# Graph network of four layers on one core: active rows moved between edges by a list for each partition and predicated copies, in place of ranks and a landing table

### What does this kernel compute?

```python
edge_index = jnp.stack([src, dst])
x = _layernorm(x + _L0_gnn_ref(x, src, dst), axis=-1)            # APPNP, 10 steps of h[src] summed by dst
x = _layernorm(x + _L1_gnn_ref(x, attn_w, src, dst), axis=-1)    # attention over in-edges
x = _layernorm(x + _L2_gnn_ref(x, edge_weight, edge_attr_3, edge_index, w1, b1, w2, b2), axis=-1)
x = _layernorm(x + _L3_gnn_ref(x, edge_index, W1, b1, W2, b2), axis=-1)   # two graph convolutions
```

### What was edited?

The landing table, the ranks, their matmuls and the packed lists go. Each partition's own list of 64 candidate edges is fetched straight into the first 64 columns of the SBUF tile, in 64 indirect transfers. Before the rows are used, `spread` moves them to the columns of their edges: in eight steps, by 128, 64, ..., 1 columns, a predicated copy moves those rows whose way has that bit. The marks of the moves are made once, in the place where the rank masks were. A predicated copy then takes the place of the add.

```diff
-            pool.wait_ge(x_summed, 1)
...
                     pool.wait_ge(table_stored, 16 * stored)
-                    pool.wait_ge(x_ready, 1)
-                    for k in range(2):
-                        fetch(lambda c: bufG[:, c * D:(c + 1) * D], table, x_src_i, (k + 1) * XC // 2,
-                              rows_landed[k], k * XC // 2)
-                    for k in range(2):
-                        pool.wait_ge(rows_landed[k], 16 * XC // 2 * (l + 1))
-                        put(landing, lambda c: bufG[:, c * D:(c + 1) * D], x_own_i, rows_put, (k + 1) * XC // 2,
-                            k * XC // 2)
+                    fetch(lambda c: bufG[:, c * D:(c + 1) * D], table, cand_slot_i, K1, rows_landed)
...
-                    sp.wait_ge(rows_put, 16 * XC * (l + 1))
-                    by_edge = landing[0:E, :].rearrange("(p j) d -> p (j d)", p=P)
-                    for c in range(PARTS):
-                        sp.dma_start(bufG[:, part(c, D)], by_edge[:, part(c, D)]).then_inc(rows_loaded[c], 16)
...
+            def spread(l):
+                dve.wait_ge(rows_landed, 16 * K1 * (l + 1))
+                for b in reversed(range(STEPS)):
+                    by = 1 << b
+                    stretches = [(by, T)]
+                    if by >= K1:
+                        stretches = [(to, min(to + K1, T)) for to in range(by, T, 2 * by)]
+                    for to, end in stretches:
+                        n = end - to
+                        short_step(V.copy_predicated(
+                            G_jd[:, to:end][:, ::-1, :],
+                            moves[:, b, to:end][:, ::-1].unsqueeze(2).to_broadcast([P, n, D]),
+                            G_jd[:, to - by:end - by][:, ::-1, :]))
+
             def add_rows(l, c):
                 cols = part(c)
-                dve.wait_ge(rows_loaded[c], 16 * (l + 1))
-                short_step(V.tensor_tensor(xs[:, cols, :], xs[:, cols, :], G_jd[:, cols, :], ALU.add))
+                short_step(V.copy_predicated(
+                    xs[:, cols, :], act_cells[:, cols].unsqueeze(2).to_broadcast([P, cols.stop - cols.start, D]),
+                    G_jd[:, cols, :]))
                 return cols
...
-            link(V.tensor_tensor(x_low, xb(0).unsqueeze(2).to_broadcast([P, K1, P]),
-                                 x_iota[:].unsqueeze(1).to_broadcast([P, K1, P]), ALU.is_equal))
-            link(V.tensor_tensor(x_high, xb(1).unsqueeze(2).to_broadcast([P, K1, XC]),
-                                 x_iota[:, 0:XC].unsqueeze(1).to_broadcast([P, K1, XC]), ALU.is_equal))
-            for f in range(4):
-                link(V.tensor_tensor(x_marked[:, :, f, :], x_high, xb(2 + f).unsqueeze(2).to_broadcast([P, K1, XC]),
-                                     ALU.mult))
-            dve.sem_inc(x_marked_ready, 1)
+            ways, moving, step_i = (t[:].bitcast(I32) for t in (leaf, ta, lnw))
+            link(V.tensor_copy(act_cells[:], act[:]))
+            link(V.tensor_tensor_scan(ta[:], ones[:], act[:], 0.0, ALU.mult, ALU.add))
+            link(V.scalar_tensor_tensor(out=lnw[:], in0=slot_f[:], scalar=row0, in1=ta[:],
+                                        op0=ALU.subtract, op1=ALU.subtract))
+            link(V.scalar_tensor_tensor(out=lnw[:], in0=lnw[:], scalar=float((1 << STEPS) + 1), in1=act[:],
+                                        op0=ALU.add, op1=ALU.mult))
+            link(V.tensor_copy(ways, lnw[:]))
+            for b in range(STEPS):
+                link(V.tensor_scalar(step_i, ways, b, 1, ALU.logical_shift_right, ALU.bitwise_and))
+                link(V.tensor_copy(moves[:, b, :], step_i))
+                if b < STEPS - 1:
+                    link(V.tensor_tensor(moving, ways, step_i, ALU.mult))
+                    link(V.tensor_tensor(ways, ways, moving, ALU.subtract))
+                    link(V.tensor_tensor(ways[:, 0:T - (1 << b)], ways[:, 0:T - (1 << b)], moving[:, 1 << b:T], ALU.add))
...
             with dve.If(path < K2 + 1):
+                spread(0)
                 for c in range(PARTS):
                     cols = add_rows(0, c)
```

More of the change, by code:

```diff
@@ L50 @@
 K1 = 64
-XC = 46
+STEPS = 8
 K2 = 24
@@ L117, in gnn_kernel @@
     E2 = P * K2
-    assert E < 1 << SLOT_BITS and T < 1 << (24 - SLOT_BITS)
+    assert T <= 1 << STEPS and E < 1 << SLOT_BITS and T < 1 << (24 - SLOT_BITS)
     norm = [sqrt(4 * pi) * sqrt(2 * lo + 1) / sqrt(sum(MULT * (2 * min(lo, li) + 1) for li in (0, 1)))
@@ L132, in gnn_kernel @@
     messages = nc.dram_tensor("messages", (E + max(E2, RC), D), F32).ap()
-    landing = nc.dram_tensor("landing", (E + P * K1, D), F32).ap()
     tables = [nc.dram_tensor(f"edge_table_{i}", (E, D), F32).ap() for i in range(5)]
@@ L214, in gnn_kernel @@
         cand_slot_i = sb("cand_slot_i", [P, K1], I32)
[L216 to L220, removed]
-        x_count = sb("x_count", [P, 1])
[L222 to L228, removed]
+        x_count = sb("x_count", [P, 1])
+        moves = sb("moves", [P, STEPS, T], mybir.dt.uint8)
+        act_cells = sb("act_cells", [P, T], mybir.dt.uint8)
         cand_col = sb("cand_col", [P, K1])
@@ L372, in gnn_kernel @@
         cand_ready = sem("cand_ready")
[L373 to L378, removed]
+        rows_landed = sem("rows_landed")
         cand_landed = sem("cand_landed")
@@ L560, in layer_rows @@
                 with sp.If(path < K2 + 1):
-                    sp.wait_ge(rows_put, 16 * XC * (l + 1))
-                    by_edge = landing[0:E, :].rearrange("(p j) d -> p (j d)", p=P)
-                    for c in range(PARTS):
-                        sp.dma_start(bufG[:, part(c, D)], by_edge[:, part(c, D)]).then_inc(rows_loaded[c], 16)
+                    sp.sem_inc(sp_tick, 1)
                 with sp.Else():
@@ L606, in _ @@
             nc.gpsimd.iota(e_slot_i[:], pattern=[[1, K2]], base=0, channel_multiplier=K2).then_inc(iota_done, 1)
-            nc.gpsimd.iota(x_id_i[:], pattern=[[P, XC]], base=0, channel_multiplier=1).then_inc(iota_done, 1)
             nc.gpsimd.iota(r_slot_i[:], pattern=[[1, RB]], base=E, channel_multiplier=RB).then_inc(iota_done, 1)
             H = GROUPS // 2
-            pool.wait_ge(iota_done, 5)
+            pool.wait_ge(iota_done, 4)
             def gather(first, table, width, staged=staged, landed=landed):
@@ L823, in _ @@
             hand_on(D, tail=tails)
[L826 to L833, removed]
             pe.wait_ge(s_tail, 1)
@@ L1038, in _ @@
             act_e.dma_start(messages[0:E, :].rearrange("(p j) d -> p (j d)", p=P), zeros).then_inc(zeroed, 16)
-            act_e.dma_start(landing[0:E, :].rearrange("(p j) d -> p (j d)", p=P), zeros).then_inc(zeroed, 16)
             act_e.dma_start(short_slots[0:NR, :].rearrange("(p n) a -> p (n a)", p=P), zeros[:, 0:NR // P]).then_inc(zeroed, 16)
@@ L1187, in _ @@
             dve.wait_ge(dst_loaded, 16)
-            dve.wait_ge(iota_done, 5)
+            dve.wait_ge(iota_done, 4)
             link(V.tensor_scalar(src_slot_i[:], dst_i[:], LOW - 1, None, ALU.bitwise_and))
@@ L1580, in _ @@
             link(V.tensor_tensor(fits[:, 0:1], fits[:, 0:1], longest[:], ALU.max))
-            dve.sem_inc(x_counted, 1)
-            dve.wait_ge(zeroed, 48)
+            dve.wait_ge(zeroed, 32)
             link(V.tensor_copy(xs[:], G_rec[:, :, 0:D]))
@@ L1602, in _ @@
             dve.sem_inc(table_ready, 1)
[L1606 to L1630, removed]
@@ L1666, in _ @@
             link(V.memset(e_cont[:, 0:1], 0.0))
[L1667 to L1677, removed]
-            link(V.tensor_tensor(x_own[:], x_own[:], x_id[:], ALU.subtract))
-            link(V.tensor_tensor(x_own[:], x_own[:], x_got[:, 1, :], ALU.mult))
-            link(V.tensor_tensor(x_own[:], x_own[:], x_id[:], ALU.add))
-            link(V.tensor_copy(x_own_i[:], x_own[:]))
-            dve.sem_inc(x_ready, 1)
-            link(V.tensor_scalar(x_before[:, 1:2], x_before[:, 1:2], float(K2 - P * XC), float(T + 1), ALU.add, ALU.min))
-            link(V.tensor_tensor(fits[:, 0:1], fits[:, 0:1], x_before[:, 1:2], ALU.max))
             dve.wait_ge(s_rec_landed, 16 * K2)
@@ L2081, in _ @@
                 part_marks()
+                spread(1)
                 last_part_sum(1)
@@ L2124, in _ @@
             with dve.If(path < K2 + 1):
+                spread(2)
                 last_part_sum(2)
```

### Where does the old version spend its time?

How to read it: one execution, slowest core, us unless ns; L and a number is a source line. 1 busy time by engine, 2 the same in 40 slices (tenths; PEclk the granted TensorE clock), 3 DMA queues, 4 the chain that set the end, 5 groups by cost and what they waited for, 6 DMA issues and landing times.

```text
span 2339.0 us, 11787 instructions
## 1 busy us (share of the span) xinstructions
PE 806.9 (34%) x2563; PEld 412.4 (18%) x2563; DVE 1359.0 (58%) x1875; ACT 350.3 (15%) x456; POOL 1406.9 (60%) x1261
## 2 busy tenths in 40 slices
PE   9659999001002600000017777760000890000000
PEld 2134555001001200000003333330000660000000
DVE  9967887393213176953969999999803641290000
ACT  0056655100000001200020000001100450010000
POOL 7875777688677782783037776000773077457776
PEclk9879999555555755555555555555555895555555
DMA  3295444410000010101021111000101100100010
GB/s 100 60 345 190 138 128 121 163 62 1 3 12 7 14 62 33 34 11 62 0 81 44 42 48 38 20 12 25 37 13 60 46 16 12 63 18 25 25 29 16
DMA packets 74627, 129.57 MB, mean 55 GB/s; under 512 B 32541, under 2 KB 57758, under 8 KB 72166
## 3 DMA queue, kind: packets, MB, share of 16 engines
q1 hardware_dynamic: 24214, 69.63, 7.9%
q0 software_dynamic: 40064, 18.67, 4.9%
q10 hardware_dynamic: 10320, 40.98, 4.7%
HBM read 61.47 MB, written 57.58 MB: 51 GB/s over the span
## 4 chain that ended last, share of the span: by engine, by line
POOL 43%; DVE 23%; issue 18%; PE 7%; DMA 5%; ACT 1%; DVEq 1%; SPq 0%; POOLq 0%; ACTq 0%; PEldq 0%
POOL bufG L653 9%; POOL ring_rows L619 8%; POOL out L631 7%; POOL landing L658 6%; POOL cand_feeders L653 5%; POOL xd L641 4%; PE ps L736 4%; DVE bufB L2041 3%; DVE bufN L2053 2%; POOL messages L658 1%; DVE bufB L1367 1%; PE ps L933 1%; DMA ring_rows<-xd 1%; POOL short_slots L658 1%; DVE bufA L1355 1%
## 5 line engine op out<-in xcount | busy, mean ns | idle before, releaser
L653 POOL DMA_INDIRECT bufG<-edge_table,x_src_i x138 | 203.2, 1473 | 383.9 <-DMA edge_table<-xd 241.2
L900 PE MATMUL ps<-w2c_sb,bufN 65*128 65x384 f32 x392 | 266.2, 864 | 153.2 <-DVEq L2052 81.8
L619 POOL DMA_INDIRECT ring_rows<-edge_table,ring_idx x196 | 191.3, 976 | 176.1 <-DMA ring_idx<-src_slot_i 115.3
L641 POOL DMA_INDIRECT xd<-in_x,dst_i x196 | 245.9, 1255 | 61.8 <-issue 59.4
L631 POOL DMA_INDIRECT out<-ring_rows,ring_idx x196 | 202.1, 1031 | 105.3 <-issue 57.8
L619 POOL DMA_INDIRECT ring_rows<-node_records,ring_idx x196 | 193.1, 985 | 81.9 <-issue 61.4
L900 PEld LDWEIGHTS ps<-w2c_sb,bufN 65*128 65x128 f32 x392 | 124.8, 331 | 293.7 <-issue 181.0
L1456 DVE TENSOR_TENSOR xs<-xs,bufG 128x1344 f32<-128x1344 f32 (+1 forms) x15 | 22.0, 1465 | 257.2 <-DMA bufG<-landing 255.9
L658 POOL DMA_INDIRECT landing<-bufG,x_own_i x138 | 133.8, 969 | 42.1 <-issue 42.1
L817 PE MATMUL ps<-bufB,link_f 128*128 128x32 f32 x10 | 3.2, 412 | 398.2 <-DVEq L1528 308.6
L653 POOL DMA_INDIRECT cand_feeders<-feeders,cand_slot_i x64 | 108.0, 1687 | 24.3 <-issue 19.2
(11 more groups left out here) (451 smaller groups left out, 2192.6 us busy)
## 6 DMA issues: line engine op xcount, KB each, us to landing
bufB<-in_x ACTq DMA_DIRECT2D x27, 512.0 KB
out<-bufB ACTq DMA_DIRECT2D x25, 512.0 KB, 2.7
edge_table<-xd SPq DMA_DIRECT2D x12, 672.0 KB, 3.0
bufG<-landing SPq DMA_DIRECT2D x12, 672.0 KB, 5.9
node_records<-bufA SPq DMA_DIRECT2D x4, 1700.0 KB, 6.6
node_records<-bufG SPq DMA_DIRECT2D x4, 1700.0 KB, 8.7
bufN<-in_wt_cols ACTq DMA_DIRECT2D x30, 224.0 KB, 3.3
bufG<-in_x SPq DMA_DIRECT2D x4, 1600.0 KB
```

The source lines that it names most:

```text
L619: pool.indirect_dma_start(ring_rows[:, h, c * width:(c + 1) * width], None, table, bass.IndirectOffsetOnAxis(ap=ring_idx[:, h, c:c + 1], a ...
L641: pool.indirect_dma_start(xd[:, c, :], None, x[0:NR, :], bass.IndirectOffsetOnAxis(ap=dst_i[:, c:c + 1], axis=0)).then_inc(xd_landed, 16)
L653: pool.indirect_dma_start(dest(c), None, table, bass.IndirectOffsetOnAxis(ap=idx[:, c:c + 1], axis=0)).then_inc(landed, 16)
L900: mm(ps[:, k % 6, 0:R_DIM], hid[s][:, c * P:(c + 1) * P], w2c_sb[:], start=True, stop=True).then_inc(r_ready, 1)
```

### What were the times without the change?

| quantity | before |
|---|---|
| median of 3 runs | 2341.2 us |
| profiled execution, its own time | 2340.8 us |
| its span | 2339.0 us |
| VectorE busy | 1359.0 us (58%) |
| GpSimd busy | 1406.9 us (60%) |
| TensorE busy | 806.9 us (34%) |
| chain that ended last, by engine | GpSimd 43%, VectorE 23%, issue 18%, TensorE 7%, DMA 5% |
| gathers of an exchange on that chain | 9% of the span |
| scatters into `landing` on that chain | 6% of the span |
| fetches of `cand_feeders` on that chain | 5% of the span |

### Faster or slower?

The kernel needs nearly the same time, 0.4% more.

The changed kernel takes 2351.5 us (median of six runs, 2349.19 to 2352.18) against 2341.14 us before: the ratio is 1.004, with a 95% interval of 1.0029 to 1.0051. It is 10.4 us slower, a small and certain loss where a gain of 15 us had been forecast.

A forecast was written before the change was run, and what follows sets the result against it. Where the change acts, one engine at a time was taken to bound the kernel: GpSimd issuing an indirect transfer every 1.25 us, VectorE waiting for the rows. Sum: 2341 - 16 (preparation) + 1 (exchanges) = 2326 us, range 2306 to 2402.

The forecast's parts named there:

- About 2 us from the end of the gathers until the last row lands: In each exchange, after the 18 additional gathers (22.5 us): about 2 us until the last row lands, before VectorE's predicated copies.
- The predicated copies that spread the rows, at 43.5 us an exchange: VectorE's eight copies, 39,840 elements per partition, at a two-input fp32 operation's rate: 42.5 us, about 43.5 with gaps.
- The danger named there: Strongest way to the other side: copies at a transposing write's rate, spread 69 us, kernel about 2403 us; slower: chance 0.30.
- An exchange as "a wash": 68 us replace 69.7: 1 or 2 us won in second and third exchange, perhaps 4 us lost in the first.
- 16 us saved in the preparation: Candidate fetches, held up by big mask operations, take 25.9 us instead of 7.5; with small mark operations 16 us saved.

### Why was the prediction wrong?

The prediction gave 2326 us, 15 us faster; the kernel took 2351.5 us, 10.4 us slower. The time is within the range, the direction is not. **The main cause is the list's empty places: 2700 of the 8192 entries that an exchange gathers name one row of the table, and for that the last rows of an exchange land 6.1 to 6.6 us later.** With the empty places pointed at different rows and the rest left as it was, the three exchanges got 20.0 us shorter, and the kernel took 2332.5 us and was faster than before (0.9959, interval 0.9945 to 0.9973).

- **About 2 us from the end of the gathers until the last row lands: wrong, and the step that failed.** The forecast names no row for this term; the gathers of the kernel before land in 2.4 us (median of 138). Measured were 8.6 to 9.0 us in each of three exchanges, with the DMA engines 78% busy at 9 GB/s in the last 12 us of the third. With different rows it was 2.3 to 2.5 us, and the 20.0 us that this saves in three exchanges are most of the 25.5 us between forecast and measurement. The forecast counted transfers and asked nothing of what their indices point at. The trace of the kernel before held a sign of it: there too the packed list ends in empty places with index 0 (5888 places for 5492 active edges, so that the last three gathers of an exchange read nothing else), and the last two gathers of its exchanges land in 3.9 to 4.0 us (median of the two); the scatters behind them hid it. The Trainium skill, "DMA: Bandwidth & Descriptors", in the section on the anatomy of a DMA that GpSimd issues, gives such a transfer a fixed cost of about 2.0 us; with different rows the trace agrees (2.3 to 2.5 us), and with one shared row it does not.
- **The predicated copies that spread the rows, at 43.5 us an exchange: near, 2.2 us short.** The longest step took 7052 ns for 6240 elements a partition, 1.13 ns each, against 1.07 for a two-input operation:

```profile
L1425 DVE COPY_PREDICATED bufG<-moves,bufG 128x6240 f32<-128x6240 uint8 x3 | 21.2, 7052 | 0.1
```

  A spread lasts 45.7 us; three add 6.7 us to the forecast. The danger named there, a predicated copy so slow that the spread takes 69 us, did not come true.
- **An exchange as "a wash", 18 more gathers and the spread for the scatters and the reload: right in kind, optimistic in size.** With the shared row out of the way the three exchanges lose 8.8 us to the kernel before, against 1 us forecast, and 6.7 us of that is the longer spread: 6.0 us lost in the first, 0.3 won in the second, 3.1 lost in the third, where GpSimd pauses 3.33 us between two gathers. With the spread left out as well the kernel took 2198.1 us in one run, 134.3 us less: what the deleted scatters and the reload had cost, the spread costs again, on VectorE, which had sat idle there, so none of it is hidden.
- **16 us saved in the preparation, because large mask operations of VectorE no longer hold up GpSimd's fetches: right, 17.7 measured.** The mechanism holds too. With six mask operations of the old sizes put back into the changed kernel it took 2368.9 us, 17.4 us more, and a fetch of 0.94 us lasted 8.29 us under one of them. The Trainium skill, "SBUF — State Buffer", section "SBUF: two separate sides", describes an SBUF port pair that VectorE and GpSimd share and that one of them holds for a whole instruction. The trace agrees with that in so far as each of the six held fetches ended 0.8 us after a VectorE operation; a fetch that began 0.02 us behind the start of the largest one was not held, and no run shows the port itself.

So the sum that the runs support is -17.7 us in the preparation, +20.0 us for the shared row, +8.8 us for the exchanges otherwise, and about -0.5 us between them: 10.6 us, the difference of the spans.

### What carries over to other kernels?

The padding of an index list is traffic like any other: spread it over different rows, or the whole list may wait at one; here that was 20 us in three exchanges. When a replacement moves work from DMA to an engine that sat idle in that stretch, price the work whole, since the idle time was the wait that it replaces. And look at what a large operation on VectorE does to the issue of indirect transfers on GpSimd: here the whole gain of the change, 17.7 us, lay in that side effect.

### What did the runs show of the hardware that was not expected?

- One row of 128 bytes read by 2700 of the 8192 entries of an exchange put the last landing off by 6.1 to 6.6 us and raised the DMA share to 0.78 at 9 GB/s. Single packets of GpSimd's queue took 0.70 us on average in the last 12 us before the third spread (213 packets filled 78.1% of 16 engines), 0.06 us when the empty places named different rows (310 filled 9.8%), and 0.13 us when they named one row for a transfer and another for the next (296 filled 20.8%). The same lists, index 0 in every empty place, read 4-byte entries of another table in the preparation of both kernels, and the last landing there was 3.2 us (first line before the change, second after), so the slowdown does not come with every repeated index.

```profile
593.23 3.15 DMA cand_feeders<-feeders,cand_slot_i
576.39 3.19 DMA cand_feeders<-feeders,cand_slot_i
```

- With one row for all empty places of a transfer and another for the next, the landing was 3.4 to 3.5 us in one run: repetition within a transfer cost about 1 us.
- GpSimd paused 3.2 to 4.2 us between two gathers of the third exchange in the changed kernel and in all four variants of it. Counted in the traces it came ahead of the same indirect transfer, the 958th of 1168, each time: 4.0 to 4.2 us where empty places share rows, 3.2 to 3.3 us where they do not. In the kernel before, with 1252 such transfers, the longest pause in which GpSimd waited for nothing that the profile shows is 2.6 us. The cause stays open.
